# Order and start of weight loads in a one-core vision tower: second-layer weights behind the last value products

### What does this kernel compute?

```
x: (16, 3, 96, 96)
h = rms_norm(rms_norm(patches(x), g1) @ Wp + bp, g2)      # 36 tokens x 192, patches of 16 x 16 x 3
h = h + attention(layernorm(h), w_qkv, w_out)             # 12 heads of 16; the keys also serve as values
n = layernorm(h)
patch tokens (30): gelu(n @ W1 + b1) @ W2 + b2            # 192 -> 768 -> 192
class token i (6): for the 2 expert pairs (a, c) of i:
                       e = gelu(n_i @ A1_W[a] + A1_b[a]) @ A2_W[c] + A2_b[c]
                   the pair with the larger gate of softmax(n_i @ G_W[i]) is taken
h = h + concat(class, patch)
```

### What was edited?

The loads of `wo` and of the gate weights move from ahead of the `a1` loads and their biases to behind them. A wait for the last value products (`pv_ps`, 8 units) is put ahead of the loads of `a2` and `w2`. No computing engine's program changes.

```diff
             sp.dma_start(b1[:], moe_b1.rearrange("(m r) -> r m", m=M),
                          allow_slow_non_contiguous=True).then_inc(w1_in, 16)
 
-            wo_rows = w_out.rearrange("(p g s d) e -> s p g d e", p=2, g=2, s=SLOTS)
-            for s in range(SLOTS):
-                for p in range(2):
-                    sp.dma_start(wo[2 * D * s:2 * D * (s + 1), p, :], wo_rows[s, p]).then_inc(wo_in, 16)
-            for u in range(NU_E):
-                for rows, of, at in ((slice(0, P), slice(0, P), F), (slice(ER, P), slice(P, E), F + 4 + FH)):
-                    sp.dma_start(a1[rows, u, at:at + 4].rearrange("r (v g) -> r v g", v=2),
-                                 g_w[2 * u:2 * u + 2, of, :].rearrange("v r g -> r v g")).then_inc(gw_in, 16)
             for a in range(NE):
                 sp.dma_start(a1[:, a, 0:F], a1_w[a, 0:P, :]).then_inc(a1_in, 16)
...
                 sp.dma_start(b1v[PPAD * v:PPAD * (v + 1), :],
                              a1_b[NU_E + v:NU_E + v + 1, :].broadcast_to([PPAD, F])).then_inc(a1_in, 16)
 
+            wo_rows = w_out.rearrange("(p g s d) e -> s p g d e", p=2, g=2, s=SLOTS)
+            for s in range(SLOTS):
+                for p in range(2):
+                    sp.dma_start(wo[2 * D * s:2 * D * (s + 1), p, :], wo_rows[s, p]).then_inc(wo_in, 16)
+            for u in range(NU_E):
+                for rows, of, at in ((slice(0, P), slice(0, P), F), (slice(ER, P), slice(P, E), F + 4 + FH)):
+                    sp.dma_start(a1[rows, u, at:at + 4].rearrange("r (v g) -> r v g", v=2),
+                                 g_w[2 * u:2 * u + 2, of, :].rearrange("v r g -> r v g")).then_inc(gw_in, 16)
             for u in range(NU_E):
                 rows = slice(2 * B * u, 2 * B * (u + 1))
                 sp.dma_start(b2u[rows, :], a2_b[u:u + 1, :].broadcast_to([2 * B, E])).then_inc(a2_in, 16)
...
+            sp.wait_ge(pv_ps, NU)
             a2_rows = a2_w.rearrange("a (m r) e -> a r m e", m=M)
             for a in range(NE):
                 sp.dma_start(a2[:, a, :, :], a2_rows[a]).then_inc(a2_in, 16)
             sp.dma_start(w2[:], moe_w2.rearrange("(m r) e -> r m e", m=M)).then_inc(w2_in, 16)
```

### What did one profiled run look like?

The page is one execution under the profiler, slowest core; times in us unless marked ns, Lnnn a source line. Parts: engine busy times, 40 slices in busy tenths (PEclk is TensorE's granted clock), DMA queues, the critical chain, the costliest instruction groups (busy, mean ns, idle before and its releaser), DMA issues.

```text
span 87.7 us, 2094 instructions
## 1 busy us (share of the span) xinstructions
PE 77.0 (88%) x743; PEld 61.9 (71%) x743; DVE 55.9 (64%) x181; ACT 42.2 (48%) x115; POOL 35.6 (41%) x71
## 2 busy tenths in 40 slices
PE   3995999969999799999999396779999999999950
PEld 3984799869956569698898285631367767799930
DVE  2855988996599749988787334697898601142110
ACT  0645669942647815799877443242885522000000
POOL 6947043976555952223568718803280000000000
PEclk9999999999999999999999999999999999999999
DMA  0798989568122999999999999100000000001211
GB/s 1 206 252 232 258 176 189 78 213 159 50 19 13 305 283 350 168 219 257 237 246 342 313 310 294 36 0 0 7 4 0 0 0 0 7 0 51 67 45 39
DMA packets 13402, 11.90 MB, mean 136 GB/s; under 512 B 4846, under 2 KB 11440, under 8 KB 13392
## 3 DMA queue, kind: packets, MB, share of 16 engines
q1 hardware_dynamic: 13280, 11.47, 52.1%
q10 hardware_dynamic: 112, 0.30, 1.2%
HBM read 11.32 MB, written 0.44 MB: 134 GB/s over the span
## 4 chain that ended last, share of the span: by engine, by line
PE 63%; DMA 10%; DVE 10%; SPq 6%; issue 5%; ACT 2%; POOL 1%; DVEq 0%
DMA bp_bc<-in_L_tok_bp_dram 10%; PE bank L837 9%; PE bank L611 7%; PE bank L492 5%; PE bank L771 5%; SPq L246 5%; PE bank L664 4%; PE bank L656 4%; PE bank L640 3%; PE bank L627 3%; DVE xr_buf L1194 3%; PE bank L775 3%; PE bank L572 3%; PE bank L818 2%; PE bank L824 2%
## 5 line engine op out<-in xcount | busy, mean ns | idle before, releaser
L492 PE MATMUL bank<-wp_g,xT_buf 128*128 128x192 f32 (+2 forms) x60 | 11.5, 331 | 0.2 <-ACT xT_buf L858 0.2
L492 PEld LDWEIGHTS bank<-wp_g,xT_buf 128*128 128x128 f32 (+2 forms) x60 | 9.4, 179 | 0.4 <-DVE xT_buf L1051 0.4
L428 POOL TENSOR_TENSOR p_sb<-s_sub,e_inv 108x288 f32<-108x288 f32 x8 | 5.3, 668 | 9.1 <-DVE e_inv L1229 9.1
L384 POOL TENSOR_TENSOR rs<-ve,neg_half 128x1 f32<-128x1 f32 (+1 forms) x7 | 4.5, 641 | 9.4 <-DVE ve L1135 5.7
L837 PE MATMUL bank<-w,x_buf 128*128 128x192 f32 (+1 forms) x48 | 8.1, 326 | 0.0
L837 PEld LDWEIGHTS bank<-w,x_buf 128*128 128x128 f32 (+1 forms) x48 | 7.8, 183 | 0.0
L611 PE MATMUL bank<-k_bd,xr_buf 112*108 112x72 f32 x64 | 7.2, 258 | 0.5 <-DVE k_bd L1247 0.5
L611 PEld LDWEIGHTS bank<-k_bd,xr_buf 112*108 112x108 f32 x64 | 6.6, 174 | 1.4 <-DVE xr_buf L1194 0.7
L858 ACT ACTIVATE xT_buf<-bank,g_sb 128x144 f32<-128x144 f32 x16 | 5.0, 378 | 3.4 <-PE bank L481 3.4
L464 PE MATMUL bank<-ident 128*128 128x128 f32 x24 | 4.7, 374 | 1.5 <-POOL ident L326 1.5
L656 PE MATMUL bank<-pT,kp 100*32 100x36 f32 x192 | 3.9, 201 | 1.8 <-issue 1.8
(11 more groups left out here) (165 smaller groups left out, 181.9 us busy)
## 6 DMA issues: line engine op xcount, KB each, us to landing
a<-in_L_ffn_A_W_dram SPq DMA_DIRECT2D x5, 576.0 KB, 8.8
a<-in_L_ffn_A_W_dram SPq DMA_DIRECT2D x5, 384.0 KB, 5.2
x_buf<-in_x_dram SPq DMA_DIRECT2D x5, 288.0 KB
a<-in_L_ffn_A_W_dram SPq DMA_DIRECT2D x2, 480.0 KB, 10.1
wp_g<-in_L_tok_Wp_dram SPq DMA_DIRECT2D x2, 288.0 KB, 6.0
w<-in_L_ffn_moe_W_dram SPq DMA_DIRECT2D x1, 576.0 KB, 8.1
x_buf<-in_L_ffn_moe_W_dram SPq DMA_DIRECT2D x1, 384.0 KB, 3.5
x_buf<-in_L_ffn_moe_W_dram SPq DMA_DIRECT2D x2, 192.0 KB, 4.1
```

Of the source, the lines that this page charges most:

```text
L384: nc.gpsimd.tensor_tensor(rs[:, w, cols], ve[:, w, cols], neg_half[:, 0:group[1] - group[0]], ALU.pow).then_inc(rs_ready, 1)
L428: nc.gpsimd.tensor_tensor(p_sb[:, u % RING, :, 0:N], e_sb[:, u % RING, :, :], e_inv[:, u % RING, :].rearrange("p (k o) -> p k o", o=1) .br ...
L492: last = nc.tensor.matmul(bank[EMB_BANK[t]][0:ROWS[t], 0:E], xT[:, kt, OFF[t]:OFF[t] + ROWS[t]], wp_g[:, (kt % 2) * C + kt // 2, :], start ...
```

### How fast was the old version?

| | us |
|---|---|
| time, median of 3 runs | 88.91 (88.46 to 88.94) |
| the profiled execution's own time | 89.48 |
| its span in the profile | 87.7 |
| PE busy | 77.0 (88%) |
| DVE busy | 55.9 (64%) |
| ACT busy | 42.2 (48%) |
| share of the chain that ended last: PE / DMA / DVE / issue | 63% / 10% / 10% / 5% |

### What was predicted before the run?

TensorE was taken to bound the kernel where the change acts. Of the 1.47 + 0.33 = 1.8 us lost in pauses, 1.5 us were to come back: 88.9 - 1.5 = 87.4 us, between 86.7 and 89.0.

### Did it help?

The kernel now needs 0.87% less time.

| | before | after |
|---|---|---|
| median, us (15 runs each) | 89.01 | 88.24 |
| lowest | 88.46 | 87.48 |
| the profiled execution's own time | 89.48 | 87.76 |
| its span in the profile | 87.7 | 86.0 |

The ratio of after to before is 0.9913, 95% interval 0.9887 to 0.9940: faster by 0.9%, about 0.77 us. Forecast were 87.4 us and 1.5 us. The two traces differ by 1.7 us, more than twice what the medians do; most of what follows is about that.

A forecast was written before the change was run, and what follows sets the result against it.

The forecast's parts named there:

- That nothing waits for a weight, so that only the hole can give time: Attention loop and feed-forward parts: the chain of waits is almost all matmuls, so moving loads can't shorten a wait for data.
- That the hole is TensorE waiting for its own instructions: Value products of one unit, stopped 1.47 us after 15 of 24 matmuls: instruction packet shares DMA engines with weights at 301 GB/s.
- That the hole is worth 1.47 + 0.33 us, less a little: Value products in the loop and at 53.1 us: most of 1.8 us comes back, 1.5 us taken off.
- That the second-layer weights would still come in time: `a2`, started at about 53.6 us, lands at 65.4 us; VectorE wants it at 66.90, TensorE at 71.59.
- That the stream of first-layer and small loads would end near 40 us: Before the output product needs `wo` at 47 us; the loop's second half then finds the DMA engines quiet.
- That fetches behind 54 us would stall instead, 91.5 us: Instruction fetches meet the `a2` stream: two stalls of 1.47 us, one more near 25 us; slower by over 0.5%: 0.12.

### Why was the prediction right in direction and wrong in size?

**The main cause.** In the kernel before, TensorE runs out of instructions in the middle of a group of value products, because the packet with its next instructions queues behind the stream of second-layer weights on the same DMA engines. With these weights held back until the last value products, the packet passes 4.6 us earlier (43.1 instead of 47.7 us), and the hole is gone: 1.71 us in the profiled pair, 0.72 us in each of two further traces of the kernel before, against 0.77 us between the medians (89.01 and 88.24). With the wait put in alone the kernel took 87.84 us and 0.9871 (0.9795 to 0.9947) of the time before; with four transposes taken out of TensorE's program far ahead, the hole moved by exactly four matmuls. What the medians do not resolve is a small hole: with the reordering alone, but the second layers' biases loaded last, the packet was late again (47.2 us) and the trace has a hole of 0.19 us, yet over all its executions the kernel took 88.30 us, no longer than the 88.39 us of the reordering alone, which has no hole.

The Trainium skill, Runtime: NRT & Kernel Launch, section "Instruction fetch mechanics", says that each sequencer fetches its own instructions over a DMA queue of its own, in blocks of 16 KiB or 256 instructions, and that the cost of crossing a block is mostly hidden. The trace agrees on the size of the blocks (one packet shows as 0.02 MB, six as 0.10 MB). On the cost it agrees where the packet passed 4.7 to 5.6 us ahead of the cut; with a weight stream of about 300 GB/s ahead of the packet, 0.19 to 1.47 us of it were not hidden.

**That nothing waits for a weight, so that only the hole can give time: held.** Apart from the hole the two chains are the same piece by piece from 18.25 us on, to 0.02 us.

**That the hole is TensorE waiting for its own instructions: held.** It was an inference from a pause inside a group without a wait; the moved boundary and the packet's times bear it out. That queue q8 is TensorE's is still read from these times, not from a label. One other instruction queue, q14, has a packet near the hole too, but it fits less well: in the five traces with a hole TensorE goes on 2.1 to 3.2 us after it, and 2.45 to 2.77 us after the packet of q8.

**That the hole is worth 1.47 + 0.33 us, less a little: this step failed, twice.** The sum took 1.5 us off; the medians differ by 0.77. First, 0.33 us at the last value products were counted as the same loss. They are still there after, and in all eight traces, whatever the DMA engines did. They are a wait for data that the profile labels "issue". The last value products come straight behind those of the unit before, and wait for ScalarE's copies of their keys (`pe.wait_ge(kp_ready, 2 * (u + 1))`). In the kernel before, these copies end at 52.46 + 0.54 = 53.00 us, and TensorE's first weight load of the group starts at 53.07:

```profile
52.46 0.54 ACT L949 ACTIVATE kp<-bank 100x192 f32<-100x192 f32 x2
...
53.07 0.38 PEld L656 LDWEIGHTS bank<-pT,kp 100*32 100x32 f32 x24 [0.42 <-issue]
```

After the change the copies end at 51.31 us and the weight load starts at 51.37. This is read from the traces; no run changed it. Second, 1.47 us was read from one execution that took 89.48 us where the median is about 89.0. Two further traces, of 88.85 and 89.13 us, show 0.48 us. With the slower restart around it (1.11 us for the group instead of 0.39) that is 0.72 us, nearly the measured gain. That the profiled execution lay half a microsecond above the median was in the table, and was a reason to take the one term that could vary at less than its full length.

**That the second-layer weights would still come in time: held.** At 301 GB/s they were put at 65.4 us against a need at 66.9. The last of them landed at 63.3 us and VectorE used them at 65.20 us, without idle time before it, 1.70 us earlier than before. The loads were issued from 51.90 us, as the last value products also end 1.7 us earlier, and the stream ran at 325 to 350 GB/s. The reserve was 1.9 us for VectorE, where 1.5 us were forecast, and over 6 us for TensorE (first use 69.9 us).

**That the stream of first-layer and small loads would end near 40 us: 3 us off, at no cost.** The gate weights, six transfers of 1 or 2 KB, held SyncE's queue from 32.27 to 38.59 us, and the last bias load was issued at 42.9 us. The output product needs its weights at 47 us.

**That fetches behind 54 us would stall instead, 91.5 us: did not happen.** This was the forecast's way to a slower kernel, with two late fetches in the new stream and one more near 25 us. No packet of this queue passes near 25 us, and only one meets the new stream, at 63.6 us:

```profile
q1 hardware_dynamic: 39, 0.03, 99.6%
q8 instruction: 1, 0.02, 71.8%
```

It is late as well. Before, the same packet passed at 62.1 us; with TensorE 1.7 us ahead that would be 60.4 us, so the stream cost it about 3.2 us (an estimate from these times). Yet no matmul group on the chain is cut there. From 60 to 66 us TensorE has 39 matmuls, in the value loop 79 in the 4 us from 44 to 48 us: a block lasts longer there, and a late packet has time to come.

**What the reordering adds.** Alone it took 88.39 us, ratio 0.9927 (0.9886 to 0.9968), by an accident of time: it delays the issue of `a2` from 39.3 to 42.8 us, and the instruction packet slips through at 43.6 us. Beside the wait it adds nothing that these runs resolve; the intervals of the wait alone and of the whole change overlap.

### What carries over to other kernels?

A gap labelled "issue" in the middle of a run of equal matmuls, with no wait between them, pointed to late instructions here; the same label ahead of a whole group (the 0.33 us) was a wait for another engine. Look for the packet of the instruction queue ahead of it and at what the DMA engines were carrying then. Keep bulk loads that are not yet needed out of stretches where an engine runs many short instructions, or start them just behind the fetch; with the reordering alone the stream set in about 1 us behind the packet, and there was no hole. Before such a gap is put into a sum at its full length, take a second trace: its place is fixed by the program, its size is not.

### What did the runs show of the hardware that was not expected?

- The same program had a hole of 1.47, 0.48 and 0.48 us in three traces, at the same matmul. The packet passed 0.99, 1.74 and 1.85 us ahead of the group.
- TensorE resumed 2.45 to 2.77 us after the packet passed, in five traces, of which the packet's own transfer is about 1.15 us (estimated from 71.8% of 16 engines over 0.1 us).
- After a hole the 9 remaining products took 0.32 us, where the whole group of 24 takes 0.39.
- Value products took 0.46 us for 24 with the DMA engines idle and with 321 to 363 GB/s flowing alike.
